# Unread TensorE products ahead of waits, and a written-out loop, in the fast-weights stage of a vision tower

**Trace summary.** How to read it: one execution, slowest core, us unless ns; L and a number is a source line. 1 busy time by engine, 2 the same in 40 slices (tenths; PEclk the granted TensorE clock), 3 DMA queues, 4 the chain that set the end, 5 groups by cost and what they waited for, 6 DMA issues and landing times. The chain is left out here.

```text
span 12432.1 us, 250572 instructions
## 1 busy us (share of the span) xinstructions
PE 11043.1 (89%) x85552; PEld 6751.7 (54%) x85552; DVE 6272.9 (50%) x17573; ACT 3884.4 (31%) x7109; POOL 3225.3 (26%) x5969
## 2 busy tenths in 40 slices
PE   7999999878888888588878878878886999999999
PEld 5666666545555555355555555555553444444444
DVE  7888888666666666423232233232232444444444
ACT  4555555445555555211111111111111222222222
POOL 5655665444555555200000001000000000000000
PEclk9999999989999999677767778776777999999999
DMA  0000000000000000000000000000000000000000
GB/s 8 12 12 12 12 12 12 15 10 16 15 14 16 15 15 15 11 2 2 2 2 2 2 2 2 2 2 2 2 2 8 9 8 9 8 8 9 8 9 8
DMA packets 324837, 104.15 MB, mean 8 GB/s; under 512 B 301143, under 2 KB 324379, under 8 KB 324379
## 3 DMA queue, kind: packets, MB, share of 16 engines
q1 hardware_dynamic: 323708, 96.32, 3.3%
q10 hardware_dynamic: 672, 0.80, 0.0%
HBM read 57.60 MB, written 65.14 MB: 10 GB/s over the span
## 5 line engine op out<-in xcount | busy, mean ns | idle before, releaser
L642 POOL TENSOR_SCALAR k_rows<-kt,head_mask 64x196 f32<-64x196 f32 x3840 | 1700.6, 461 | 1289.3 <-ACT kt L520 1254.3
L1686 PE MATMUL e_bank<-e_xt,e_w 128*128 128x512 f32 x3136 | 1603.3, 641 | 0.0
L567 DVE TENSOR_REDUCE row_max<-bank 128x8 f32<-128x392 f32 x1024 | 576.3, 563 | 973.8 <-PE bank L446 962.2
L530 ACT COPY probs_t<-bank 128x512 f32<-128x512 f32 x1024 | 600.5, 586 | 1409.8 <-PE bank L457 1385.8
L446 PE MATMUL bank<-k_rows,q_rows 128*64 128x392 f32 x3840 | 1001.4, 548 | 5.0 <-POOL k_rows L642 4.6
L1686 PEld LDWEIGHTS e_bank<-e_xt,e_w 128*128 128x128 f32 x3136 | 558.8, 196 | 788.6 <-issue 786.4
L1734 DVE TENSOR_SCALAR e_hid<-e_bank 128x512 f32<-128x512 f32 x784 | 538.3, 690 | 780.2 <-PE e_bank L1686 762.2
L470 PE MATMUL bank<-v_blk,probs_t 128*64 128x18 f32 x16384 | 923.6, 214 | 1.7 <-DVE oa L593 1.7
L470 PEld LDWEIGHTS bank<-v_blk,probs_t 128*64 128x64 f32 x16384 | 821.6, 137 | 168.7 <-issue 160.1
L1705 PE MATMUL e_bank<-e_hid,e_w 128*64 128x512 f32 x3136 | 871.0, 634 | 0.0
L1732 ACT ACTIVATE e_hid<-e_bank 128x512 f32<-128x512 f32 x784 | 468.2, 597 | 1275.5 <-PE e_bank L1686 1275.5
(11 more groups left out here) (361 smaller groups left out, 18503.6 us busy)
## 6 DMA issues: line engine op xcount, KB each, us to landing
first<-xo SPq DMA_DIRECT2D x256, 49.0 KB
xa<-shifted_in SPq DMA_DIRECT2D x256, 49.0 KB
second<-xo SPq DMA_DIRECT2D x256, 49.0 KB
e_xg<-x_tokens SPq DMA_DIRECT2D x98, 128.0 KB, 2.2
out<-e_res SPq DMA_DIRECT2D x98, 128.0 KB, 2.0
x_tokens<-second SPq DMA_DIRECT2D x112, 85.8 KB
shifted_in<-first SPq DMA_DIRECT2D x112, 36.8 KB
shifted_in<-first SPq DMA_DIRECT2D x16, 224.0 KB
```

The lines of the kernel that those rows point to most:

```text
L530: nc.scalar.copy(probs_t[:, p % 2, :, :].rearrange("p a b -> p (a b)"), ps_pt[p % 2][:, :]).then_inc(pt_ready, 1)
L567: nc.vector.tensor_reduce(row_max[:, p % 2, :], s, AX.X, ALU.max).then_inc(max_ready, 1)
L642: i = nc.gpsimd.tensor_scalar(rows_of(group)[0:C, u, windows, h, :], src_k, head_mask[:, h:h + 1], 1.0, ALU.mult, ALU.mult)
L1686: nc.tensor.matmul(ps_h[n % 4][:, :], w1[:, e, half * P:(half + 1) * P], xt[:, u, :], start=True, stop=True).then_inc(h_psum, 1)
```

**Old kernel.**

| | us |
|---|---|
| median of 3 runs | 12368.74 (12239.68 to 12396.24) |
| the profiled execution, its time | 12433.77 |
| its span | 12432.1 |
| TensorE busy in the span | 11043.1 (89%) |
| VectorE busy in the span | 6272.9 (50%) |
| ScalarE busy in the span | 3884.4 (31%) |
| GpSimd busy in the span | 3225.3 (26%) |
| TensorE busy from 6300 to 9300 us, at a mean granted clock of 0.77 | 2553.29 of 3000 |

**Computes.**

```python
def _mlp(params, z):
    W0, W1, P0, P1 = params
    h = z @ W0 + z @ P0
    h = jax.nn.silu(h)
    return h @ W1 + h @ P1

def step(carry, xs):
    cp, cm = carry
    k_t, v_t, q_t, a_t, th_t, e_t = xs
    g = jax.vmap(jax.grad(loss_fn))(cp, k_t, v_t)          # mean((mlp(k) - v) ** 2)
    s = lambda c: c[:, :, None]
    nm = jax.tree_util.tree_map(lambda m, gg: m * s(e_t) - s(th_t) * gg, cm, g)
    np_ = jax.tree_util.tree_map(lambda p, m: p * (1.0 - s(a_t)) + m, cp, nm)
    out_t = jax.vmap(_mlp, in_axes=(0, 0))(np_, q_t)
    new_carry = jax.lax.stop_gradient((np_, nm))
    return (new_carry, out_t)
```

**Change tried.** A helper `keep_busy` issues a matrix product of the identity with the first columns of a state tile into a PSUM bank whose content is not needed at that time; nobody reads the result. It is called at four places in each step after the first (128, 128, 384 and 128 columns), at four in the first step (384, 128, 384 and 128), and in the setup (twice 512, then 128 and 128). In TensorE's program the hardware loop over the seven sub-pieces becomes a loop of the generating program, so that the seven are written out one after the other; the other engines keep their loops.

```diff
+                def keep_busy(bank, n):
+
+                    mm(bank[:, 0:n], ident[:, :], s0_t[:, 0:2, :].rearrange("p b f -> p (b f)")[:, 0:n], start=True, stop=True)
+
@@ setup @@
                     need(pe, new_act, g * 12 + 1)
                     need(pe, new_dve, g * 12 + 1)
+                    for _ in range(2):
+                        keep_busy(ps_pred, 512)
                     need(pe, diag_ready, g * 4 + 4)
...
                     last.then_inc(scaled_psum, 1)
+                    keep_busy(ps_pred, 128)
                     need(pe, ends_ready, g * 3 + 3)
...
                     mm(ps_lr[:, 0:2 * P], kq_t[:, 0:P], kq_t[:, :], start=True, stop=True).then_inc(gram_psum, 1)
+                    keep_busy(ps_pred, 128)
                     need(pe, pads_ready, g * 2 + 2)
@@ step @@
                     if n == 0:
+                        keep_busy(ps_pred, 384)
                         need(pe, h0_ready, g + 1)
+                    if n:
+                        keep_busy(ps_dp, 128)
                     for half, bank in enumerate(h_banks):
...
                         mm(ps_hr[:, 0:F], gk[:, :], dh[:, :], start=True, stop=True).then_inc(hr_psum, 1)
+                    keep_busy(ps_dp, 128)
                     for at, (half, (r, j, b)) in enumerate((h, image) for h in range(2) for image in images()):
...
                     last.then_inc(pred_psum, 1)
+                    keep_busy(ps_da, 384)
                     need(pe, dp_ready, q + 1)
...
+                    keep_busy(ps_da, 128)
                     need(pe, dp_pad_ready, q + 1)
@@ chunk @@
-                    with pe.Fori(0, J) as s:
+                    for s in range(J):
                         g = i * J + s
                         setup(g)
```

**Forecast.** The prediction took TensorE to bound the fast-weights stage. Each of 28 sub-pieces would fall from 141 to 124 to 126 us, about 470 us in all, giving 11900 us, range 11700 to 12150 us.

**After the run.** The edit saved 4.6% of the run time.

The changed kernel takes 11769.96 us (median of 4 runs, 11766.9 to 11771.93) against 12382.49 us: the ratio is 0.954, 95% interval 0.946 to 0.962. The kernel before scatters over 232 us (12239.68 to 12471.85), the changed one over 5 us.

A forecast was written before the change was run, and what follows sets the result against it.

The forecast's parts named there:

- Two lengths of step, and the clock between them: Fast-weights steps: 9.41 and 13.62 us with the same 0.90 us hole, the lower clock costing about 21 us a sub-piece.
- The price of the products: Fast-weights steps: the unread products ahead of the pads are not fully hidden; all four cost 0.4 us a step.
- The loop and the setup: Ahead of each sub-piece: dropping the loop's jump saves 1 to 2 us, the setup's unread products take about as much.
- a longer program text: TensorE's instruction fetch: longer text would add to the slow case, but the stage streams its instructions already; no size given.
- The drop at the setup: Setup of each sub-piece: the clock's drop probably stays for some microseconds, worth about 2 us.
- The sum: Fast-weights stage: a sub-piece goes from 141 to 124 to 126 us; 28 times 16 to 17 is about 470 us.
- The place of the products: Holes where TensorE waits: unread products there may keep the clock up; 384 columns fit the 0.90 us hole.
- The other side: Fast-weights steps: clock falls anyway, products outlast holes by 1.9 us, 425 us more over 224 steps, 12790 us; slower 0.04.

**Why the prediction came out right, and where its steps were off.**

**The main cause.** The kernel is faster because the unread products keep TensorE at its upper clock through the fast-weights stage. The granted clock of the stage rose from 0.76 to 0.96. Before, 148 of 196 steps were long, up to 13.8 us instead of 9.41 us, because the products behind a short wait ran at the lower of the two levels; with the products none was. The products alone, with the hardware loop kept, gave 11841.53 us (ratio 0.955); the written-out loop alone gave 12620.57 us (ratio 1.019, 1.012 to 1.026), slower than before.

The Trainium skill, "TensorE: Matmul & The Clock Gate", section "What's actually happening", says that the lower clock is the default and that activity releases it. The traces agree: in the kernel before, whose setup has no unread products, its 32 products on `k_pad`, the padded keys, take 3.64 us in 26 of 28 setups, at a granted clock of 0.50; behind the setup's unread products they take 1.93 us in all 28, at 1.00, also behind the four waits of 17.5 us at a chunk's start. The same page of the Trainium skill, section "A second HAM failure mode: psum-queue depth-cycling", tells of another kernel, in which short idle times between groups of matmuls let the clock go up and down. The trace before agrees, with idle times of 0.25 to 0.90 us in a step and 148 falls of the clock behind the longest of them, in 224 steps; but with 384 unread columns put elsewhere in the step, the same 0.90 and 0.29 us stood and only the first step of each sub-piece was long.

**Two lengths of step, and the clock between them.** The prediction read 9.41 and 13.62 us as the same step at two clocks, and put the clock's cost at 21 us a sub-piece. That was right, in kind and in size: the steps and the ends of the last ones lost 497 and 50 us although the unread products cost 63 us there, so the clock's part is about 609 us, 21.7 us a sub-piece. The setup stood outside these 21 us; it lost another 48 us.

**The price of the products.** The prediction took 0.4 us a step. Measured is 9.69 - 9.41 = 0.28 us, 63 us over 224 steps. The three products of 128 columns are most of that: without them, with the 384 columns ahead of `dp` and the setup's products left, the kernel took 11720.06 us, 50 us less than the changed one, and the steps in its profile 48.5 us less.

**The loop and the setup.** The prediction set what the loop saves against what the products in the setup cost, and called it even. With the products in place the loop's writing-out is worth 71.6 us (11841.53 with the loop kept, 11769.96 without), 52 us of it in the gap ahead of a sub-piece, which is 2.9 to 3.5 us with the loop and 1.0 us, a wait for ScalarE's copy, without it. The prediction spread the 61.0 us of idle time in the kernel before over 20 sub-pieces, 3 us each; two of the 20 start a chunk, behind ScalarE's copy, so that it is 3.4 us at each of the other 18. The prediction also weighed that TensorE must fetch a longer program text; all 21 rows of this gap between 6000 and 8700 us end with ScalarE's copy, so no row shows such a wait. The Trainium skill, "Runtime: NRT & Kernel Launch", section "Instruction fetch mechanics", says that a taken branch to a place that is not at hand waits until the instructions there are fetched. The trace agrees in that the gap of 2.9 to 4.0 us was there with the loop and gone without it; what filled it no run here shows.

**The drop at the setup.** The prediction kept 2 us a sub-piece, 56 us, for a clock that falls there. That term missed, its sign too. In the changed kernel the setup's granted clock is 1.00 in 24 of 28 setups and 0.82 to 0.88 in the four that start a chunk, and the setups took 364.1 us instead of the 411.6 of the kernel before. The products in the setup and ahead of the first step are the reason: with the 384 columns ahead of `dp` alone the setups took 445.5 us, with these products added 364.4.

**The sum.** The prediction came to about 470 us, and 661 were gained between the two profiled spans (612 between the medians). Over the 28 sub-pieces it had 588 us for the clock in the steps, less 84 for the products, nothing for the loop and the setup's products together, less 56 for the drop. Measured are about 609, less 63, 67 from the answers to the next setup, where the gap lies, and 48 in the setup in place of the 56 lost. So the loop and the setup were mis-sized, by about 170 us together, and all misses went the same way; the main term was right, and the time still came 130 us under the forecast, 70 us above the range's lower end.

**The place of the products.** The prediction put the products where TensorE waits, so that they hold the clock at little cost. In the kernel before, the granted clock falls behind the wait for `dp` in 148 of 224 steps, always within 1.2 us of the first product behind it; with the 384 columns in that wait it falls there in none. What the prediction did not have is that the clock can be held from elsewhere: moved to where TensorE does not wait, the 384 columns held it in all steps but the first of each sub-piece, at 0.84 us a step (10.25 - 9.41), and the kernel took 11981.63 us, a ratio of 0.966 to before. Nor is it the number of columns alone: as three products of 128 in the shorter waits, with the wait for `dp` empty, they let the clock fall in 60 steps, at 11933.82 us.

**The other side.** The strongest case against, put beforehand at 12790 us, would have needed a clock that falls in spite of the products, which then outlast their waits by 1.9 us a step. No step of the changed kernel was long.

**Still open.** Why the written-out loop without products made long steps more frequent (176 of 196 instead of 148) was not tried. With it 16 sub-pieces took 153.6 us to 0.1 us; with the hardware loop, whose gap varies from 2.9 to 4.0 us, they took anything from 126 to 157 us. That the even gap lets a slow pattern repeat itself is only argued. Why one product of 384 columns outside the wait for `dp` holds the clock in more steps than three of 128 is open too.

**What to carry to other kernels.**

When one product or one step has two lengths in a trace, with the same operands and the same wait ahead of it, look at the granted clock of both before looking for a new wait; a chain of short steps can lose it although no wait in a step is longer than a microsecond. Look for the wait behind which it falls: unread products can hold the clock, and in that wait they are nearly free. Here the one ahead of `dp` held the steps at 9.42 us instead of 9.41, while three more in a step's shorter waits cost 50 us and gave nothing more. Try a change of the loop's form together with the clock's cure and not by itself: the same written-out loop cost about 200 us alone (12620.57 against 12421.9 us of the kernel before beside it) and gave 72 us with the products in place.

**What the runs showed of the hardware that was not expected.**

- Writing the loop out without unread products took 2.4 us off a gap, 24 times, and made the kernel slower by a ratio of 1.019: the stage's granted clock went from 0.76 to 0.72.
- An idle time of 0.90 us in each step does not bring the clock down by itself: with 384 unread columns elsewhere in the step, 168 of 196 steps took 10.25 to 10.37 us with that idle time in them. Yet nearly every fall of the clock in a step, over the four kernels that leave this idle time empty, comes within 1.2 us of the first product behind it (411 of 412).
- The kernels without a long step scatter least: the changed kernel over 5 us in 4 runs, the two others without one over 4 and 15. The kernel before, with 148 long steps, spread over 232 us. Between these it is not in order: 71 us with 176 long steps, 38 with 49, 36 with 3, 10 with 28 that are the first of each sub-piece.
